# Turned queries of an attention kernel in a new order: rope rows, swaps, rotations, low parts and latents at other steps

## The chip, the core and the metric

The kernel runs on one core of a Trainium2 chip as one program. The metric is the device time of one execution in microseconds (us). The engines are TensorE (PE), VectorE (DVE), ScalarE (ACT), GpSimd (POOL) and SyncE (SP, which here issues the DMA transfers). Each works through its own list of instructions in order and waits on semaphores for the others.

## The reference, cut to what matters

The input is 8 sequences of 512 tokens with 256 features. After a layer norm, an attention with low-rank latents and a mixture of 8 expert feed-forwards are computed from the same normed tokens, and the output is `x + s * silu(ffn)`. The attention has 16 heads:

```
q_a = xn @ q_a_w.T;  q = rmsnorm(q_a, q_a_ln_w) @ q_b_w.T        # per head 128 nope + 64 rope
kv_a = xn @ kv_a_w.T;  c_kv, k_rope = kv_a[:64], kv_a[64:]
kv = rmsnorm(c_kv, kv_a_ln_w) @ kv_b_w.T                          # per head 128 k_nope + 128 v
q_rope = q_rope * cos + rotate_half(q_rope) * sin                 # k_rope likewise
scores = (q_nope @ k_nope.T + q_rope @ k_rope.T) * 192 ** -0.5    # causal
s = (softmax(scores) @ v) @ o_w.T
```

## The kernel before, in words

The kernel has a front (norm, experts, weights, the first batch's latents and the queries of its first two pairs of heads) and then `attend`, which this change is about. The key up-projection is folded into the query weights, so a head's query and key are 128 wide: 64 latent and 64 rope numbers. All products are made in single precision from a high and a low part, as three matmuls: high x high, high x low, low x high.

`attend` is a list of 512 steps, written out by hand. Step `s` is one score tile of 128 queries: batch `s // 64`, head `s // 4 % 16`, tile `t = s % 4`, with `(t + 1) * 128` keys. Two heads make a pair of eight steps; pair `n` starts at step `8n`. Every engine runs over the same steps and does, in each, what constants put there:

- PE makes the scores of the step (line 306, or line 1408 for `t = 0`, which takes the query unsplit). Every eighth step it projects a pair's output (line 1427), at `s % 4 == 1` it mixes a head's values (line 1448), and at the end of a step it makes that step's jobs: `rope` and `nope` (the query matmuls of a pair, five each, line 334), `mixedT` (transposes), and in each batch four `latent` and four `flip` jobs that prepare the next batch. Two score banks let PE run at most two steps ahead of DVE's row maxima. The jobs share three work banks in turn.
- DVE takes the row maxima of the step's scores (line 1312, "probs"), then the low parts of the previous step's jobs, the scaling of a latent (`scale_queries`), the low part of a query (`query_lo`, line 300), the normalisation of a mixed head (lines 1331, 1334), and the low part of the softmax in two pieces, 768 and 512 wide, at `s % 4` of 2 and 3 (line 1343).
- ACT makes the exponentials of the step before (line 1261), copies the jobs out of the work banks (`copy_rope`, `copy_nope`, latents, flips, mixed rows), makes the high part of a query (`query_hi`, line 295) and of the softmax (line 1275).
- POOL rotates the rope rows of a pair (`rotate`, lines 276 and 277: rows times cosine, swapped rows times sine), adds them into the turned query `qt` (`add_rotated`, lines 286 and 288), and for each latent takes the root (`root`, lines 219 and 221) and norms it (`normed`, lines 240 to 257). Twice a batch it adds the residual (line 1220).
- SP swaps the halves of the rope rows by four DMAs a pair (`swap_rope_rows`, line 268), turns the high and the low softmax of each head by DMA transposes (lines 1169 and 1175), and loads tokens, gates and residuals.

Before the change a pair's rope job stands 18 steps ahead of its scores and its nope job 10, so in every pair both jobs of two different pairs fall on the same step, the sixth. `rotate` is three steps behind the rope job, `add_rotated` one behind the nope job. The high part of the first head is at `8n - 5` and of the second at `8n - 1`, their low parts one step later each. Rope rows, swapped rows and turned queries have two buffers, one for each parity of the pair: ACT's copy of a rope job waits until the pair two before is added up. Latents are made at steps 9, 17, 25, 33 of a batch's 64, flips at 21, 29, 37, 41, and DVE scales a latent's queries two steps behind it.

Of the kernel before, what the change touches and what calls it, by code (L numbers as in the profile page):

```python
# [29 lines left out]
P = 128  # L30
# [27 lines left out]
LAG_H, LAG_L = (4, 5), (6, 7)  # L58

MIXED_TURN, PROJECT = 20, 24  # L60
LATENT_STEPS, FLIP_STEPS = (9, 17, 25, 33), (21, 29, 37, 41)

LAG_Q = 2


ROPE_STEP, NOPE_STEP, LAG_ROTATE, LAG_ADD = -18, -10, 3, 1

QUERY_H, QUERY_L = (-5, -5), (-4, -4)
TANH_STEP, GATE_STEPS, OUT_STEPS = 44, (46, 50), (17, 18)

BY_TENSOR, BLOCKS = 2, ((0, 3), (3, 6), (6, 10))
# [187 lines left out]
    engine.wait_ge(keep["s_latents_split"], done + 1)  # L259


def swap_rope_rows(sp, keep, copied, n):

    sp.wait_ge(*copied)
    half = ROPE // 2
    for first in range(0, P, ROPE):
        for a, b in ((first, first + half), (first + half, first)):
            sp.dma_start(keep["rope_swap"][a:a + half, n % 2, :], keep["rope_rows"][b:b + half, n % 2, :]) \  # L268
                .then_inc(keep["s_swapped"][n % 2], 16)


def rotate(engine, keep, n):

    rows, swap = keep["rope_rows"][:, n % 2, :], keep["rope_swap"][:, n % 2, :]
    engine.wait_ge(keep["s_swapped"][n % 2], 4 * 16 * (n // 2 + 1))
    engine.tensor_tensor(rows, rows, keep["cos_turned"][:, :], ALU.mult)  # L276
    engine.tensor_tensor(swap, swap, keep["sin_turned"][:, :], ALU.mult).then_inc(keep["s_query_products"], 1)  # L277


def add_rotated(engine, keep, copied, n):  # L280


    rows, swap, qt = keep["rope_rows"][:, n % 2, :], keep["rope_swap"][:, n % 2, :], keep["qt"]
    engine.wait_ge(*copied)
    engine.wait_ge(keep["s_query_products"], n + 1)
    engine.tensor_tensor(qt[KV_LORA:, n % 2, 0, :], rows[KV_LORA:], swap[KV_LORA:], ALU.add)         .then_inc(keep["s_first_turned"], 1)  # L286
    engine.wait_ge(keep["s_first_turned"], n + 1)
    engine.tensor_tensor(qt[0:ROPE, n % 2, 1, :], rows[0:ROPE], swap[0:ROPE], ALU.add).then_inc(keep["s_queries_turned"], 1)  # L288
    engine.wait_ge(keep["s_queries_turned"], n + 1)
# [86 lines left out]
def front(nc, own, ctx, bank, keep, x, q_a_w, q_a_ln, q_b_w, kv_a_w, kv_a_ln, kv_b_w, o_w, b1, w1, w2, b2, cos_t, sin_t,  # L376
# [154 lines left out]
    def sync(sp):  # L531
# [66 lines left out]
        for e in range(EXPERTS):  # L598
            if e + 2 < EXPERTS:
                load_w1(e + 2)  # L600
            if e in (3, 4):
                load_pair(e + 3)
            if e == 4:
                load_first_tokens()
            if e in (0, 2):

                load_x(e + 4)
            if e < 3:
                load_pair(e + 2)
            if e in (0, 2):  # L610
                load_x(e + 5)
            if e in (1, 3, 5):
                store_tokens((e + 1) // 2)
            if e == 2:
                load_pair(5)
            if e == EXPERTS - 2:

                sp.wait_ge(s_w1s, FT * (EXPERTS - 1))
                for i, table in enumerate((cos_t, sin_t)):
                    rows = keep["rope_rows"][:, i, :].rearrange("p (t h f) -> p t h f", t=TILES, h=2)  # L620
                    for hh in range(2):
                        sp.dma_start(rows[:, :, hh, :], table.rearrange("(t p) f -> p t f", p=P)).then_inc(s_tables, 16)
            if e == EXPERTS - 1:
                swap_rope_rows(sp, keep, (s_work_hi, number["rope", 0] + 1), 0)

                sp.wait_ge(s_w1s, FT * EXPERTS)
                swap_rope_rows(sp, keep, (s_work_hi, number["rope", 1] + 1), 1)
            store_z(e)
            if e + 2 < EXPERTS:
                load_b2(e + 2)  # L630
                load_w2(e + 2)
            if e == 1:

                sp.wait_ge(s_work, number["down", 1] + 1)
                for table, values_of in ((keep["cos"], cos_t), (keep["sin"], sin_t)):
                    sp.dma_start(table[:, :, :], values_of.rearrange("(t p) f -> p t f", p=P)) \
                        .then_inc(keep["s_rope"], 16)
# [372 lines left out]
def attend(nc, own, ctx, bank, keep, xt_dram, z_dram, x, out):  # L1010
# [90 lines left out]

        return (s_work_hi, n + 1) if jobs[n][0] in BY_SCALAR else (s_work_free, freed[n])

    def head_of(s, steps):


        for hh, first in enumerate(steps):
            n, rest = divmod(s - hh * TILES - first, 2 * TILES)
            if rest == 0 and 1 <= n < BATCH * PAIRS:
                return n, hh  # L1110
        return None

    def keys_of(t):
        return (t + 1) * P
# [24 lines left out]
    def sync(sp):  # L1139
# [3 lines left out]

        def load_tokens(b, piece):

            sp.wait_ge(*((s_work, number["latent", b - 1, TILES - 1] + 1) if b > 1 else keep["first_latents"]))
            part, k = divmod(piece, KD)
            sp.dma_start(fp(xs[:, part, k, :]), xt_dram[:, part, k, b * SEQ:(b + 1) * SEQ]).then_inc(s_xs, 16)

# [1 line left out]
            first = b * SEQ + half * SEQ // 2  # L1151
            return of[first:first + SEQ // 2, :].rearrange("(t p) d -> p t d", p=P)

        def swap(n):

            if n < BATCH * PAIRS:
                swap_rope_rows(sp, keep, (s_work_hi, number["rope", n // PAIRS, n % PAIRS] + 1), n)

        for piece in range(2 * KD):
            load_tokens(1, piece)  # L1160
        sp.wait_ge(keep["s_zst"], 32 * EXPERTS)
        swap(2)
        for b in range(BATCH):
            for h in range(HEADS):
                n = HEADS * b + h
                if n < BY_DMA:
                    sp.wait_ge(s_mix, n + 1)
                    sp.wait_ge(s_hi, 2 * (n + 1))
                    sp.dma_start_transpose(turned[:, h % 4, 0:SPAN, :], split[:, h % 2, 0, :]) \
                        .then_inc(s_hi_turned[h % 2], 16)  # L1170
                    if n % 2 == 0:

                        swap(n // 2 + 3)
                    sp.wait_ge(s_lo, 4 + 2 * (n + 1))
                    sp.dma_start_transpose(turned[:, h % 4, SPAN:2 * SPAN, :], split[:, h % 2, 1, :]) \
                        .then_inc(s_lo_turned[h % 2], 16)
                if h in STORE_HEADS and b > 0:
                    half = STORE_HEADS.index(h)
                    sp.wait_ge(s_result, 2 * (b - 1) + half + 1)
                    sp.dma_start(half_rows(out, b - 1, half), gate[:, 2 * half:2 * half + 2, :]) \  # L1180
                        .then_inc(s_stored, 16)
                if h in GATE_HEADS:
                    half = GATE_HEADS.index(h)
                    if b > 0:
                        sp.wait_ge(s_stored, 32 * b)
                    sp.dma_start(gate[:, 2 * half:2 * half + 2, :], half_rows(z_dram, b, half)).then_inc(s_gate, 16)
                if h in TOKENS_HEADS and b + 2 < BATCH:
                    load_tokens(b + 2, TOKENS_HEADS.index(h))
                if h in RESIDUAL_HEADS:
                    half = RESIDUAL_HEADS.index(h)  # L1190
                    sp.wait_ge(s_gated, 2 * (b + 1))
                    sp.dma_start(aside[:, 2 * half:2 * half + 2, :], half_rows(x, b, half)) \
                        .then_inc(s_residual, 16)
# [5 lines left out]

    def gpsimd(pool):  # L1200
        for s in range(STEPS):
            for lag, of in ((LAG_ROTATE, "rope"), (LAG_ADD, "nope")):
                for n in at_step[s - lag] if s >= lag else []:
                    kind, b, at = jobs[n]
                    if kind == of == "rope":
                        rotate(pool, keep, PAIRS * b + at)
                    elif kind == of:
                        add_rotated(pool, keep, (s_work_hi, n + 1), PAIRS * b + at)
            for n in at_step[s]:
                kind, b, at = jobs[n]  # L1210
                if kind == "latent":
                    root(pool, keep, (s_work_hi, n + 1), TILES * b + at, at)
                    normed(pool, keep, TILES * b + at, b, at)
            b = s // UNITS
            if s % UNITS in OUT_STEPS and b > 0 and s < STEPS - 1:
# [65 lines left out]
    def vector(dve):  # L1281
# [22 lines left out]
        for s in range(STEPS):  # L1304
# [15 lines left out]
            if s >= LAG_Q:  # L1320
                for n in at_step[s - LAG_Q]:
                    if jobs[n][0] == "latent":
                        b, t = jobs[n][1:]
                        scale_queries(dve, keep, TILES * b + t, t)
            if head_of(s, QUERY_L):
                query_lo(dve, keep, *head_of(s, QUERY_L))
            h = mixing_at(s - 1)
            if h is not None:
                dve.wait_ge(s_mix, 4 + h + 1)
# [5 lines left out]
                                  heads[:, :, 0:KV_LORA],  # L1335
                                  inv_sums[:, h % 4, :].unsqueeze(2).to_broadcast([P, TILES, KV_LORA]),
                                  ALU.mult).then_inc(s_mix_free, 1)
            for part, cols in enumerate(PARTS):
                h = head_at(s, LAG_L[part])
                if h is not None and h < BY_DMA:  # L1340
# [24 lines left out]
    def tensor(pe):  # L1365
# [32 lines left out]
        for s in range(STEPS):  # L1398
            if s < UNITS * BATCH:
                b, h, t = s // UNITS, s // TILES % HEADS, s % TILES  # L1400
                n, hh = s // (2 * TILES), h % 2
                if t == 0:
                    pe.wait_ge(keep["s_queries_split"], 2 * n + hh + 1)
                pe.wait_ge(s_scores_free, s + 1)
                N = keys_of(t)
# [80 lines left out]
```

## Time and profile before

| | |
|---|---|
| time of three runs | 1134.81, 1136.31, 1144.88 us; median 1136.31 |
| the profiled execution | 1130.42 us, span 1128.6 us, mean granted TensorE clock 0.958 |
| busy in the span | PE 973.5, DVE 942.1, ACT 769.7, POOL 642.0 us |
| DMA | 163.80 MB, most of it on SP's queue (66.4% of 16 engines' span) |

An engine's busy time is the sum of its instructions. A matmul is counted longer than it holds the engine, since its end is modelled. "PE bank L306" in the chain or among the waits is a group by engine, written tile and line of the kernel; `a <- b` says that `a` waited for `b`. Idle time of an engine that others don't wait for costs nothing.

### The profile page before, as it was taken

Reading aid. Unit: us, or ns where it says so; the run is one execution under the profiler, and the core shown is the slowest. Engines: PE = TensorE matmul, PEld = TensorE weight load, DVE = VectorE, ACT = ScalarE, POOL = GpSimd, SP = SyncE. Lnnn points to the kernel's source line nnn. Section 1 sums busy time; section 2 is a strip of 40 time slices with the busy share of each in tenths; the row PEclk is TensorE's granted clock in tenths of the full one; section 3 lists DMA queues with packets and bytes.
Section 4 is the critical chain, followed back from the end, with each engine's and each line's share of the span. In section 5 each row is a group of like instructions: output and inputs, shape, how many; then the busy total and the mean of one; then the engine's idle time right before and its main releaser. Section 6 shows DMA issues by size and latency. Waiting matters only on the chain.

```text
span 1128.6 us, 25008 instructions
## 1 busy us (share of the span) xinstructions
PE 973.5 (86%) x8627; PEld 840.7 (74%) x8627; DVE 942.1 (83%) x2277; ACT 769.7 (68%) x1635; POOL 642.0 (57%) x689
## 2 busy tenths in 40 slices
PE   5999999996889888888788888888888898889887
PEld 4888889775777777777676776777777777777766
DVE  6978786565898789988887878888889797989997
ACT  3544555455787677777787767777777676778775
POOL 3334237248755785688467635874586467644640
PEclk9999999998999899999999889998999898999999
DMA  9577654135587577857776668567767684668684
GB/s 311 161 242 227 211 174 146 47 91 95 107 166 162 100 141 152 173 108 155 135 153 112 132 128 169 109 135 146 159 112 154 129 166 97 150 113 155 133 154 97
DMA packets 414926, 163.80 MB, mean 145 GB/s; under 512 B 348880, under 2 KB 400976, under 8 KB 414800
## 3 DMA queue, kind: packets, MB, share of 16 engines
q1 hardware_dynamic: 413888, 161.81, 66.4%
q8 instruction: 69, 1.13, 0.4%
q14 instruction: 57, 0.47, 0.1%
q10 hardware_dynamic: 912, 0.39, 0.1%
HBM read 46.01 MB, written 16.78 MB: 56 GB/s over the span
## 4 chain that ended last, share of the span: by engine, by line
PE 40%; DVE 16%; issue 8%; POOL 7%; ACT 5%; DMA 3%; SPq 2%; DVEq 0%; POOLq 0%; ACTq 0%
PE bank L306 13%; PE bank L334 11%; PE bank L1448 7%; DVE probs L1312 6%; DVE split L1343 5%; PE bank L1427 5%; DMA rope_swap<-rope_rows 3%; POOL rope_swap L277 2%; POOL rope_rows L276 2%; SPq L268 2%; DVE qt_l L300 2%; PE bank L1002 1%; PE bank L985 1%; POOL rms L221 1%; PE bank L1408 1%
## 5 line engine op out<-in xcount | busy, mean ns | idle before, releaser
L1261 ACT ACTIVATE probs<-probs,neg_max 128x128 f32<-128x128 f32 (+3 forms) x512 | 282.5, 560 | 134.7 <-DVE neg_max L1312 132.6
L1312 DVE CUSTOM_DVE_ANT_0 probs<-bank,mask 128x128 f32<-128x128 f32 (+3 forms) x512 | 247.7, 485 | 81.4 <-PE bank L306 76.6
L1343 DVE SCALAR_TENSOR_TENSOR split<-probs,split 128x768 f16<-128x768 f32 x252 | 262.3, 1041 | 0.0
L306 PE MATMUL bank<-keyt_h,qt_h 128*128 128x256 f32 (+2 forms) x384 | 154.4, 402 | 115.6 <-DVE neg_max L1312 114.9
L286 POOL TENSOR_TENSOR qt<-rope_rows,rope_swap 64x512 f32<-64x512 f32 x64 | 97.9, 1529 | 186.5 <-ACT qt L364 151.6
L1275 ACT ACTIVATE split<-probs 128x768 f16<-128x768 f32 x252 | 184.5, 732 | 0.0
L306 PEld LDWEIGHTS bank<-keyt_h,qt_h 128*128 128x128 f32 x384 | 75.6, 197 | 144.2 <-DVE neg_max L1312 139.5
L1448 PE MATMUL bank<-lat,turned 128*128 128x65 f16 (+1 forms) x3840 | 151.7, 200 | 2.1 <-issue 2.0
L276 POOL TENSOR_TENSOR rope_rows<-rope_rows,cos_turned 128x512 f32<-128x512 f32 x64 | 87.0, 1359 | 114.1 <-DMA rope_swap<-rope_rows 113.7
L1448 PEld LDWEIGHTS bank<-lat,turned 128*128 128x128 f16 x3840 | 136.1, 102 | 9.0 <-issue 3.0
L306 PE MATMUL bank<-keyt_l,qt_h 128*128 128x256 f32 (+2 forms) x384 | 134.0, 349 | 0.0
L306 PE MATMUL bank<-keyt_h,qt_l 128*128 128x256 f32 (+2 forms) x384 | 133.3, 347 | 0.0
L300 DVE TENSOR_TENSOR qt_l<-qt,qt_h 128x384 fp32r<-128x384 f32 x128 | 123.7, 967 | 0.0
L781 ACT ACTIVATE gelu<-bank,b1t 128x512 f32<-128x512 f32 x64 | 44.3, 692 | 108.9 <-PE bank L985 108.9
L277 POOL TENSOR_TENSOR rope_swap<-rope_swap,sin_turned 128x512 f32<-128x512 f32 x64 | 108.7, 1699 | 0.0
L334 PE MATMUL bank<-qlt_h,wq_h 128*128 128x512 f32 x256 | 107.3, 419 | 0.0
L658 POOL TENSOR_TENSOR w_l<-w_in,w_h 128x256 fp32r<-128x256 f32 x64 | 50.5, 795 | 99.5 <-ACT w_h L716 99.1
L288 POOL TENSOR_TENSOR qt<-rope_rows,rope_swap 64x512 f32<-64x512 f32 x64 | 103.4, 1615 | 5.0
L334 PE MATMUL bank<-qlt_h,wq_l 128*128 128x512 f32 x256 | 105.0, 410 | 0.0
L306 PEld LDWEIGHTS bank<-keyt_h,qt_l 128*128 128x128 f32 x384 | 76.2, 199 | 5.8
L306 PEld LDWEIGHTS bank<-keyt_l,qt_h 128*128 128x128 f32 x384 | 76.6, 200 | 2.7
L1002 PE MATMUL bank<-w_h,act_h 128*128 128x256 f32 x256 | 75.4, 295 | 3.3 <-DVE act_l L861 2.7
(146 smaller groups left out, 2395.8 us busy)
## 6 DMA issues: line engine op xcount, KB each, us to landing
w_in<-in_L_ffn_w SPq DMA_DIRECT2D x16, 1024.0 KB, 6.4
rope_swap<-rope_rows SPq DMA_DIRECT2D x256, 64.0 KB, 2.0
xs<-xt_scratch SPq DMA_DIRECT2D x28, 256.0 KB, 3.3
x_in<-in_L_attn_hidden_states SPq DMA_DIRECT2D x8, 512.0 KB, 5.0
z_scratch<-z SPq DMA_DIRECT2D x16, 256.0 KB, 3.3
gate<-z_scratch SPq DMA_DIRECT2D x16, 256.0 KB, 3.3
aside<-in_L_attn_hidden_states SPq DMA_DIRECT2D x16, 256.0 KB, 3.3
out<-gate SPq DMA_DIRECT2D x16, 256.0 KB, 2.8
```

The lines of the kernel that those rows point to most:

```text
L276: engine.tensor_tensor(rows, rows, keep["cos_turned"][:, :], ALU.mult)
L277: engine.tensor_tensor(swap, swap, keep["sin_turned"][:, :], ALU.mult).then_inc(keep["s_query_products"], 1)
L286: engine.tensor_tensor(qt[KV_LORA:, n % 2, 0, :], rows[KV_LORA:], swap[KV_LORA:], ALU.add) .then_inc(keep["s_first_turned"], 1)
L288: engine.tensor_tensor(qt[0:ROPE, n % 2, 1, :], rows[0:ROPE], swap[0:ROPE], ALU.add).then_inc(keep["s_queries_turned"], 1)
L300: dve.tensor_tensor(keep["qt_l"][:, n % 2, hh, :], keep["qt"][:, n % 2, hh, P:], fp(keep["qt_h"][:, n % 2, hh, :]), ALU.subtract).then_inc ...
L306: ins = pe.matmul(ps, a, w, start=(first and i == 0), stop=(last and i == 2))
L334: ins = pe.matmul(ps[:, :], w, a, start=(i == 0), stop=(i == len(pairs) - 1))
L1261: act.activation(span, span, ACT.Exp, scale=-1.0, bias=neg_max[:, t:t + 1]).then_inc(s_probs, 1)
L1275: act.activation(split[:, h % 2, 0, cols], probs[:, h % 2, cols], ACT.Copy, scale=P_SCALE) \
L1312: dve.tensor_tensor_reduce(out=probs[:, h % 2, home(t)], in0=score_bank[s % 2][:, 0:N], in1=mask[:, SEQ - N:SEQ], scale=-SCALE, scalar=-NE ...
L1343: dve.scalar_tensor_tensor(split[:, h % 2, 1, cols], probs[:, h % 2, cols], P_SCALE, split[:, h % 2, 0, cols], ALU.mult, ALU.subtract).the ...
L1448: ins = pe.matmul(mix_home(h)[:, t * LW:t * LW + wide], turned[:, h % 4, part * SPAN + START[t] + k, :], lat[:, row, of, 0:wide], start=(k ...
```

## The change

The rope job goes four steps forward, from 18 to 22 steps ahead of the pair's scores. `rotate` and `add_rotated` are no longer tied to the jobs but stand at steps `8n - 12` and `8n - 8`, and each gets a wait for a low part of an earlier pair's queries on DVE (`rotate` of pair `n` for the second low part of pair `n - 2`, `add_rotated` for the first of pair `n - 1`). High and low parts of a head `h` go to steps `4h - 3` and `4h - 1`, the low part behind the normalisation of a mixed head in DVE's order; PE waits for the low part at `t = 1` only, and for the turned query at `t = 0`. SP issues the swap of a pair in two pieces of two DMAs, at two heads. Latents, flips and the scaling get new steps, and the norming of a latent waits, from the third batch on, until the batch two before is mixed. The second batch's tokens are loaded in the front.

```diff
-LATENT_STEPS, FLIP_STEPS = (9, 17, 25, 33), (21, 29, 37, 41)
-LAG_Q = 2
-ROPE_STEP, NOPE_STEP, LAG_ROTATE, LAG_ADD = -18, -10, 3, 1
-QUERY_H, QUERY_L = (-5, -5), (-4, -4)
+LATENT_STEPS, FLIP_STEPS = (5, 13, 21, 29), (19, 27, 35, 39)
+LAG_Q = 3
+ROPE_STEP, NOPE_STEP, ROTATE_STEP, ADD_STEP = -22, -10, -12, -8
+QUERY_H, QUERY_L = -3, -1
...
-def swap_rope_rows(sp, keep, copied, n):
+def swap_rope_rows(sp, keep, copied, n, heads=(0, 1)):
     sp.wait_ge(*copied)
     half = ROPE // 2
-    for first in range(0, P, ROPE):
+    for first in (ROPE * hh for hh in heads):
...
 def rotate(engine, keep, n):
+    if n >= 2:
+        engine.wait_ge(keep["s_queries_split"], 2 * (n - 1))
     engine.wait_ge(keep["s_swapped"][n % 2], 4 * 16 * (n // 2 + 1))
...
 def add_rotated(engine, keep, copied, n):
     engine.wait_ge(*copied)
     engine.wait_ge(keep["s_query_products"], n + 1)
+    if n >= 2:
+        engine.wait_ge(keep["s_queries_split"], 2 * (n - 1) + 1)
...
             if e == EXPERTS - 1:
                 swap_rope_rows(sp, keep, (s_work_hi, number["rope", 0] + 1), 0)
+                sp.wait_ge(*keep["first_latents"])
+                for stored in s_xt:
+                    sp.wait_ge(stored, 16 * 2 * KD * TILES // 2)
+                for part in range(2):
+                    for k in range(KD):
+                        sp.dma_start(fp(xs[:, part, k, :]), xt_dram[:, part, k, SEQ:2 * SEQ]).then_inc(s_xs, 16)
                 sp.wait_ge(s_w1s, FT * EXPERTS)
                 swap_rope_rows(sp, keep, (s_work_hi, number["rope", 1] + 1), 1)
...
-    def head_of(s, steps):
-        for hh, first in enumerate(steps):
-            n, rest = divmod(s - hh * TILES - first, 2 * TILES)
-            if rest == 0 and 1 <= n < BATCH * PAIRS:
-                return n, hh
-        return None
+    def head_of(s, first):
+        h, rest = divmod(s - first, TILES)
+        return divmod(h, 2) if rest == 0 and 2 <= h < HEAD_COUNT else None
+    def pair_at(s, first):
+        n, rest = divmod(s - first, 2 * TILES)
+        return n if rest == 0 and 2 <= n < BATCH * PAIRS else None
...
-        for piece in range(2 * KD):
-            load_tokens(1, piece)
         sp.wait_ge(keep["s_zst"], 32 * EXPERTS)
-        swap(2)
+        for n in (2, 3):
+            swap(n)
...
                     sp.dma_start_transpose(turned[:, h % 4, 0:SPAN, :], split[:, h % 2, 0, :]) \
                         .then_inc(s_hi_turned[h % 2], 16)
-                    if n % 2 == 0:
-                        swap(n // 2 + 3)
+                    if n % 2 == 0 and n >= 2:
+                        swap(n // 2 + 3, (1,))
                     sp.wait_ge(s_lo, 4 + 2 * (n + 1))
                     sp.dma_start_transpose(turned[:, h % 4, SPAN:2 * SPAN, :], split[:, h % 2, 1, :]) \
                         .then_inc(s_lo_turned[h % 2], 16)
+                    if n % 2 == 1:
+                        swap((n + 7) // 2, (0,))
...
     def gpsimd(pool):
         for s in range(STEPS):
-            for lag, of in ((LAG_ROTATE, "rope"), (LAG_ADD, "nope")):
-                for n in at_step[s - lag] if s >= lag else []:
-                    kind, b, at = jobs[n]
-                    if kind == of == "rope":
-                        rotate(pool, keep, PAIRS * b + at)
-                    elif kind == of:
-                        add_rotated(pool, keep, (s_work_hi, n + 1), PAIRS * b + at)
+            n = pair_at(s, ROTATE_STEP)
+            if n is not None:
+                rotate(pool, keep, n)
+            n = pair_at(s, ADD_STEP)
+            if n is not None:
+                add_rotated(pool, keep, (s_work_hi, number["nope", n // PAIRS, n % PAIRS] + 1), n)
             for n in at_step[s]:
                 kind, b, at = jobs[n]
                 if kind == "latent":
                     root(pool, keep, (s_work_hi, n + 1), TILES * b + at, at)
+                    if b >= 2:
+                        pool.wait_ge(s_mix, 4 + HEADS * (b - 1))
                     normed(pool, keep, TILES * b + at, b, at)
...
     def vector(dve):
-            if head_of(s, QUERY_L):
-                query_lo(dve, keep, *head_of(s, QUERY_L))
             h = mixing_at(s - 1)
             if h is not None:
...
+            if head_of(s, QUERY_L):
+                query_lo(dve, keep, *head_of(s, QUERY_L))
             for part, cols in enumerate(PARTS):
...
     def tensor(pe):
                 if t == 0:
+                    pe.wait_ge(keep["s_queries_turned"], n + 1)
+                elif t == 1:
                     pe.wait_ge(keep["s_queries_split"], 2 * n + hh + 1)
```

## Rows read from the trace of the kernel before

**Rows 1.** The page's busy times of each engine, share of span, instructions

```profile
PE 973.5 (86%) x8627; PEld 840.7 (74%) x8627; DVE 942.1 (83%) x2277; ACT 769.7 (68%) x1635; POOL 642.0 (57%) x689
```

**Rows 2.** Windows by batch: length, busy of PE, PEld, DVE, ACT, POOL; clock, DMA, GB/s

```profile
686.00:797.00 111.00, 94.93 (x911) 81.88 (x911) 96.65 (x242) 83.48 (x177) 72.39 (x75) 0.95 0.73 141
...
908.00:1021.00 113.00, 97.02 (x909) 83.89 (x908) 98.08 (x242) 83.00 (x176) 70.53 (x75) 0.92 0.68 127
1021.00:1114.00 93.00, 80.89 (x842) 68.56 (x841) 87.03 (x218) 72.31 (x137) 41.71 (x27) 0.98 0.78 145
```

**Rows 3.** Timeline of VectorE: start, us, instruction; row maxima that open four pairs

```profile
686.54 0.29 DVE L1312 CUSTOM_DVE_ANT_0 probs<-bank,mask 128x128 f32<-128x128 f32 x1
...
698.65 0.29 DVE L1312 CUSTOM_DVE_ANT_0 probs<-bank,mask 128x128 f32<-128x128 f32 x1
...
757.64 0.29 DVE L1312 CUSTOM_DVE_ANT_0 probs<-bank,mask 128x128 f32<-128x128 f32 x1
...
796.95 0.29 DVE L1312 CUSTOM_DVE_ANT_0 probs<-bank,mask 128x128 f32<-128x128 f32 x1
```

**Rows 4.** Waits of the whole span: total us, times, longest

```profile
PEld bank L306 <- DVE neg_max L1312: 139.5, 99, 5.2
...
POOL rope_rows L276 <- DMA rope_swap<-rope_rows: 113.7, 58, 15.1
...
DVE q_lat L228 <- POOL rms L221: 34.6, 24, 7.0
```

**Rows 5.** The chain that ended last, through one pair: start, us, what

```profile
688.10 0.62 PE bank L306 x3
...
692.05 0.62 PE bank L306 x3
...
694.25 2.33 PE bank L334 x10
...
697.50 1.43 PE bank L1427 x12
```

**Rows 6.** Timeline of VectorE and GpSimd in a pair without latents

```profile
677.16 1.28 POOL L276 TENSOR_TENSOR rope_rows<-rope_rows,cos_turned 128x512 f32<-128x512 f32 x1 [1.52 <-DMA rope_swap<-rope_rows]
...
677.79 1.48 DVE L1343 SCALAR_TENSOR_TENSOR split<-probs,split 128x768 f16<-128x768 f32 x1
...
678.41 1.99 POOL L277 TENSOR_TENSOR rope_swap<-rope_swap,sin_turned 128x512 f32<-128x512 f32 x1
...
679.79 1.15 DVE L1343 SCALAR_TENSOR_TENSOR split<-probs,split 128x512 f16<-128x512 f32 x1
...
681.19 0.55 DVE L300 TENSOR_TENSOR qt_l<-qt,qt_h 128x384 fp32r<-128x384 f32 x1
681.66 0.42 DVE L1312 CUSTOM_DVE_ANT_0 probs<-bank,mask 128x256 f32<-128x256 f32 x1
...
683.63 0.95 DVE L1343 SCALAR_TENSOR_TENSOR split<-probs,split 128x768 f16<-128x768 f32 x1
...
685.82 0.69 DVE L1343 SCALAR_TENSOR_TENSOR split<-probs,split 128x512 f16<-128x512 f32 x1
```

**Rows 7.** The page's costliest groups: busy, mean ns of one, idle before

```profile
L1343 DVE SCALAR_TENSOR_TENSOR split<-probs,split 128x768 f16<-128x768 f32 x252 | 262.3, 1041 | 0.0
...
L300 DVE TENSOR_TENSOR qt_l<-qt,qt_h 128x384 fp32r<-128x384 f32 x128 | 123.7, 967 | 0.0
```

**Rows 8.** Timeline around two latents, GpSimd and VectorE

```profile
253.45 1.29 POOL L276 TENSOR_TENSOR rope_rows<-rope_rows,cos_turned 128x512 f32<-128x512 f32 x1 [15.09 <-DMA rope_swap<-rope_rows]
...
263.15 0.32 DVE L228 TENSOR_SCALAR q_lat<-raw,rms 128x192 f32<-128x192 f32 x1 [6.99 <-POOL rms L221]
...
704.09 0.81 POOL L219 TENSOR_SCALAR rms<-mean_sq 128x2 f32<-128x2 f32 x1
...
709.28 0.31 POOL L257 TENSOR_TENSOR lat<-values,lat 128x64 f16<-128x64 f32 x1
```

**Rows 9.** Waits of SP's queue between 195 and 300 us

```profile
SPq L268 <- POOL w_l L658: 6.3, 1, 6.3
```

More of the change, by code:

```diff
@@ L1144, in load_tokens @@
         def load_tokens(b, piece):
-            sp.wait_ge(*((s_work, number["latent", b - 1, TILES - 1] + 1) if b > 1 else keep["first_latents"]))
+            sp.wait_ge(s_work, number["latent", b - 1, TILES - 1] + 1)
             part, k = divmod(piece, KD)
@@ L1152, in half_rows, with swap @@
             return of[first:first + SEQ // 2, :].rearrange("(t p) d -> p t d", p=P)
-        def swap(n):
+        def swap(n, heads=(0, 1)):
             if n < BATCH * PAIRS:
-                swap_rope_rows(sp, keep, (s_work_hi, number["rope", n // PAIRS, n % PAIRS] + 1), n)
-        for piece in range(2 * KD):
-            load_tokens(1, piece)
+                swap_rope_rows(sp, keep, (s_work_hi, number["rope", n // PAIRS, n % PAIRS] + 1), n, heads)
         sp.wait_ge(keep["s_zst"], 32 * EXPERTS)
-        swap(2)
+        for n in (2, 3):
+            swap(n)
         for b in range(BATCH):
```

## The prediction

> **What bounds the kernel now.** I read the busy times first, then a table by batch, the waits, the chain of waits through an undisturbed pair, and single instructions there. Busy times [rows 1]: TensorE (PE) 973.5, VectorE (DVE) 942.1, ScalarE (ACT) 769.7, GpSimd (POOL) 642.0 of 1128.6 us. None fills the span, so the time lies in how they wait for each other. Attention runs from about 243 to 1114. A middle batch takes 111 us with PE 94.9 and DVE 96.7 busy. The last batch, which prepares no latents, takes 93 [rows 2].
>
> The starts of score steps [rows 3] split batch 4 by pairs of heads (eight steps each). Pair 0 takes 686.54 to 698.65, 12.1 us. Pairs 1 to 4, which carry the next batch's latents, take 59.0 together, 14.7 each. Pairs 5 to 7 take 39.3, 13.1 each.
>
> The waits [rows 4] give three leads. PE's weight loads stood idle for the scores' release by DVE 139.5 us in 99 places, 1.41 each. DVE stood idle 34.6 us for the roots that GpSimd makes for the query latents. GpSimd stood 113.7 us for rope swaps.
>
> The chain through a pair [rows 5] shows the first lead. From 692.05 PE is the chain: scores, mixing, the ten matmuls of nope and rope in one piece of 2.33, the scores, the projection of 1.43. Before that, from 688.72 (688.10 + 0.62) to 692.05, DVE is the chain: row maxima of step 2 mod 4, mixing, the 768-wide low split, row maxima of step 3. PE has about 1.3 of work there (two score tiles and the four transposes) in 3.3 us.
>
> Single instructions [rows 6] show why DVE is slow there. A 768 split takes 0.95 alone, but 1.48 when it starts 0.63 after a GpSimd rotation. GpSimd's next one starts at 678.41 and takes 1.99 rather than 1.28. A low part of queries takes 0.55 alone. So whichever engine starts first makes the other wait. Over the run [rows 7] splits take 262.3 where 126 x (0.95 + 0.69) would be 206.6, and low parts 123.7 where 128 x 0.55 would be 70.4: 109 us of DVE time.
>
> The root stall [rows 8]: at 253.45 GpSimd starts a rotation after 15.09 idle for the swap. The latent's root is behind it in GpSimd's order, and DVE stands 6.99 until 263.15 for that root.
>
> **The change part by part**, against the profiled execution (1130.4; the median of the runs is 1136.3, 5.9 above it).
>
> 1. Rope goes from step 6 of a pair to step 2 (-18 to -22), nope stays at 6. The burst of ten matmuls loses five, 2.33 / 2 = 1.17, and they land in the stretch where PE waits 1.41 for DVE. ACT's copy goes along and ACT is 83.5 of 111 busy [rows 2]. Price: -1.17 for each of the 62 rope jobs in attention, -72.
>
> 2. The low part goes from step 0 to step 3 mod 4, straight ahead of the scores that need it (only t = 1 waits for it now; t = 0 waits for the turned queries). In the odd head of a pair PE already waits there, so it puts +0.47 (start to next start) into the wait, once a pair. In the even head the projection's 1.43 covers it; with that cover gone it would be 0.47 more. Against this stands the 768 split in the same wait: uncontended it is 0.53 shorter (1.48 - 0.95). Taken as 0, with ends of -30 (all contention on the path gone as well: 0.47 x 64) and +30.
>
> 3. GpSimd's rotation starts after one low part and its addition after the other. Behind a low part DVE issues the 512 split at once (0.69), so GpSimd's first operation waits for it, and both operations (2 x 1.28) end some 3.3 us after the low part. DVE then does row maxima of steps 0, 1 and 2 (they read PSUM) and the mixing before its next 768 split. From the 512 split of 679.79 to the 768 split of 683.63 are 3.84 us [rows 6]; without the low part (0.47) and the 0.46 by which that 512 split was held up, 2.9 are left, or somewhat more where DVE waits for PE. The two fit, with a few tenths lacking at most. This is what frees DVE, and its worth is already in step 2.
>
> Against this the rule of the Trainium skill, SBUF — State Buffer, "Who interferes with whom", speaks: two-input instructions of VectorE and GpSimd share a pair of ports that the first to issue holds for a whole instruction. The rows above agree. By it the order at the low part's end decides: should GpSimd win, the sum would change sign (the slower rival).
>
> 4. Latents at 5, 13, 21, 29 and the scaling a step later. The root is now behind a rotation whose swap was issued six steps before, no longer three, so the 34.6 us go, but for some 4 (an estimate) at the start, where the swap still comes after the last z store on SP. Price -30; ends 0 and -34.
>
> 5. New queues. (a) GpSimd's root and norming take 5.5 us for a latent (704.09 to 709.59 [rows 8]) and come between rotation and addition. In pairs with latents the addition starts some 3 us late, meets the 768 split (0.8 lost) and the low part (0.5 lost): +1.3 for pairs 2 to 4 of seven batches and pair 1 of the first, 22 x 1.3 = 29. (b) Norming of a batch's first latent now waits for a mixing at step 9, with the latent made at step 5. Behind it stands the addition, and behind that ACT's copy of the rope rows two pairs on, which waits until the buffer is free. ACT then holds the exponentials and the copy for DVE's mixed rows: about 3.3 in pair 1 of six batches, 20. Ends for (a) and (b) together: 0, as ACT has room, and 90, if the whole 3 us reach the path in each of 28 pairs.
>
> 6. On SP: four swap issues become two and two, same count, and they no longer wait for ACT. The loads of the second batch's tokens go before the second swap, where SP stood 6.3 for GpSimd [rows 9], enough for four issues. 0. Transposes on SP still have six steps until mixing.
>
> Sum: -72 + 0 - 30 + 49 = -53, so 1130.4 - 53 = 1077 for such an execution. Setting half of the 5.9 on top, **1080**.
>
> The granted clock was 0.95 in batch 4 and 0.98 in the last batch [rows 2], which has no root stall: stretches at 1.2 GHz are fewer there. By the Trainium skill, TensorE: Matmul & The Clock Gate, "HAM oscillation", waits of PE lower its clock; so fewer waits would give back, by the difference of the two rows, 0.03 x 95 x 7 = 20 us more. This is an estimate, and I take 0: two batches with the same stalls stand at 0.95 and 0.92 [rows 2], as far apart.
>
> **The rivals.**
> - *GpSimd wins behind the low part* (slower). Place: the 512 split right after it. Each would wait 1.28, row maxima of the next step with it, and scores two steps on: about 1.25 a pair, 80 in all, from the point at which the release reaches GpSimd before DVE starts its split. -53 + 80 = +27: 1150 to 1170. Against it: DVE starts the next instruction before the low part's recorded end (681.19 to 681.66 for one of 0.55).
> - *The rope copy's wait binds in every pair* (no change). The addition ends about when the rope matmuls do; only two row buffers exist. If it ends 1 us later, ACT hands on 1 us in 62 pairs: -53 + 62 = +9, 1130 to 1145. For it: GpSimd's operations reach 1.99. Against: ACT is idle a quarter of the time.
> - *Latent pairs cost their upper end*: +90 in place of 49, 1105 to 1122.
> - *Freed DVE time also pays* and ACT hides step 5: 1035 to 1055.
> - *It doesn't do what it says*: GpSimd is so late that its operations fall on the splits as before. That gives step 4 alone, about 1110 to 1125, and shares the third rival's chance.
>
> **How the numbers follow.** Forecast (1055 to 1105) 0.58; freed DVE time 0.12; latent pairs or unchanged collisions 0.11; rope copy 0.10; GpSimd first 0.07; 0.02 beyond. Range 1035 to 1122: it leaves out the last three. A measurement here can tell 1% (11 us) from no change. Faster 0.81, within 1% 0.11, slower 0.08.
>
> **What would show it.** Low parts near 0.55 and splits near 0.95 and 0.69 (step 3). Pairs 5, 6, 7 and 0 near 11 us, the matmul burst 1.17 (step 1). No idle of DVE for the roots (step 4). In pairs 1 to 4, an ACT wait of the rope copy for GpSimd's addition, largest in pair 1 (step 5). It is wrong if 512 splits grow to about 1.9, if ACT waits for additions in pairs without latents, or if PE's wait for DVE merely moves to the low part.

## The result, and the profile after

The changed kernel took 1062.0 us (median of 4, 1061.0 to 1062.4) against 1135.6 before (1133.4 to 1144.9): a ratio of 0.934, 95% interval 0.928 to 0.939, or 73.5 us less. The forecast was 1080, with 1055 to 1105 as the likeliest case's own range.

The page's busy times, for the row of [rows 1]. VectorE (DVE) lost 75 us of busy time with the same instructions, TensorE (PE) 37:

```profile
PE 936.3 (88%) x8627; PEld 816.9 (77%) x8627; DVE 867.1 (82%) x2277; ACT 755.9 (71%) x1635; POOL 618.3 (58%) x689
```

Windows on batch 4, batch 6 and the last batch, with the columns of [rows 2]. A middle batch now takes 102 us instead of 111, and the granted clock is 1.00 in both that are shown. The last batch gained only 1.2 us, at a clock of 0.94 against 0.98 before, though VectorE is busy 11 us less there:

```profile
649.00:751.30 102.30, 89.50 (x907) 77.58 (x905) 85.99 (x241) 81.03 (x175) 68.60 (x75) 1.00 0.79 151
853.00:954.80 101.80, 89.37 (x907) 77.57 (x907) 86.01 (x241) 81.03 (x175) 68.56 (x75) 1.00 0.76 142
954.80:1046.60 91.80, 81.43 (x844) 72.06 (x844) 76.08 (x220) 72.21 (x137) 39.24 (x28) 0.94 0.80 148
```

The row maxima that open batch 4's pairs 0, 1, 5 and the next batch, as in [rows 3]:

```profile
649.04 0.29 DVE L1331 CUSTOM_DVE_ANT_0 probs<-bank,mask 128x128 f32<-128x128 f32 x1
...
660.65 0.29 DVE L1331 CUSTOM_DVE_ANT_0 probs<-bank,mask 128x128 f32<-128x128 f32 x1
...
717.26 0.29 DVE L1331 CUSTOM_DVE_ANT_0 probs<-bank,mask 128x128 f32<-128x128 f32 x1
...
751.33 0.29 DVE L1331 CUSTOM_DVE_ANT_0 probs<-bank,mask 128x128 f32<-128x128 f32 x1
```

Pair 0 went from 12.1 to 11.6 us, pairs 1 to 4 together from 59.0 to 56.6, and pairs 5 to 7 from 39.3 to 34.1. So pairs 5 to 7 gained most, 1.7 us each; pair 0 and the pairs that carry latents gained half a microsecond each.

The page's costliest groups, for [rows 7]. "Collisions" are the time that splits and low parts take beyond their lone lengths, since VectorE and GpSimd hold each other up. The lone lengths come to 206.6 and 70.4, so 40 us of collisions are left of 109. Sorted by pairs, 38 of these 40 lie in pairs 1 to 4 of the batches and none in pairs 5 to 7:

```profile
L1362 DVE SCALAR_TENSOR_TENSOR split<-probs,split 128x768 f16<-128x768 f32 x252 | 236.1, 937 | 0.0
...
L307 DVE TENSOR_TENSOR qt_l<-qt,qt_h 128x384 fp32r<-128x384 f32 x128 | 80.7, 631 | 0.0
```

The timelines of VectorE and GpSimd in a pair without latents, for [rows 6] (VectorE first, then GpSimd):

```profile
737.10 0.95 DVE L1362 SCALAR_TENSOR_TENSOR split<-probs,split 128x768 f16<-128x768 f32 x1
...
738.58 0.55 DVE L307 TENSOR_TENSOR qt_l<-qt,qt_h 128x384 fp32r<-128x384 f32 x1
739.05 0.69 DVE L1362 SCALAR_TENSOR_TENSOR split<-probs,split 128x512 f16<-128x512 f32 x1
```

```profile
735.52 1.29 POOL L281 TENSOR_TENSOR rope_swap<-rope_swap,sin_turned 128x512 f32<-128x512 f32 x1
739.30 1.57 POOL L293 TENSOR_TENSOR qt<-rope_rows,rope_swap 64x512 f32<-64x512 f32 x1 [2.49 <-DVE qt_l L307]
740.95 1.29 POOL L295 TENSOR_TENSOR qt<-rope_rows,rope_swap 64x512 f32<-64x512 f32 x1
```

The addition is released by the low part at 739.13 (738.58 + 0.55) and starts at 739.30, when VectorE's 512 split has run since 739.05. GpSimd is the one that waits (1.57 instead of 1.29), and VectorE runs at its lone lengths. This is step 3 of the prediction as written, and it is so in all 44 releases in pairs 5 to 7: GpSimd starts 0.21 to 0.25 us after the 512 split.

The waits of the whole span, for [rows 4] (total, times, longest):

```profile
ACT rope_rows L365 <- POOL qt L295: 104.4, 28, 5.5
...
PEld bank L313 <- DVE qt_l L307: 91.7, 101, 2.9
...
DVE mt_l L1313 <- ACT mt_h L1270: 25.5, 8, 4.1
...
DVE qlt_l L377 <- ACT keyt_h L361: 20.2, 21, 1.1
...
POOL keys L241 <- PE bank L1469: 19.9, 6, 3.3
...
DVE q_lat L229 <- POOL rms L222: 1.5, 2, 0.9
```

PE's wait for DVE is now mostly one for the low part (91.7 us, and 10.5 for the row maxima), where it was one for the row maxima (139.5): it moved, which the prediction named as a sign of being wrong, but it also shrank. The root stall fell from 34.6 to 1.5. ScalarE's (ACT) wait for the addition, named in step 5, is there: 28 times, as many as there are latents, seven in each of pairs 1 to 4. In pairs 2 to 4 VectorE then waits for ScalarE's copies of the flips (20.2). The wait of the first latent's norming is there too, six times. In pair 1 of a batch the two add up; the timelines of GpSimd, ScalarE and VectorE there:

```profile
560.39 0.88 POOL L241 TENSOR_SCALAR keys<-raw,rms 128x64 f32<-128x64 f32 x2 [3.32 <-PE bank L1469]
```

```profile
567.42 0.58 ACT L365 COPY rope_rows<-bank 128x512 f32<-128x512 f32 x1 [5.48 <-POOL qt L295]
```

```profile
569.64 0.69 DVE L1313 TENSOR_TENSOR mt_l<-bank,mt_h 128x512 fp32r<-128x512 f32 x1 [4.12 <-ACT mt_h L1270]
```

Norming waits 3.32 for the mixing, the addition behind it ends at 567.33, the rope copy has waited 5.48 for that, and VectorE 4.12 for the mixed rows behind the copy.

### The profile page after: what moved, and what is told of

Its sections match the earlier page's. It is cut to its first block and busy times, and to the rows that moved or that the text cites. A ratio compares the mean times of both kernels' runs of the same rounds, so it can differ in the third digit from the quotient of the medians.

```text
span 1060.6 us, 25165 instructions
## 1 busy us (share of the span) xinstructions
PE 936.3 (88%) x8627; PEld 816.9 (77%) x8627; DVE 867.1 (82%) x2277; ACT 755.9 (71%) x1635; POOL 618.3 (58%) x689
## 5 line engine op out<-in xcount | busy, mean ns | idle before, releaser
L1331 DVE CUSTOM_DVE_ANT_0 probs<-bank,mask 128x128 f32<-128x128 f32 (+3 forms) x512 | 243.7, 486 | 76.3 <-PE bank L313 71.3
L1362 DVE SCALAR_TENSOR_TENSOR split<-probs,split 128x768 f16<-128x768 f32 x252 | 236.1, 937 | 0.0
L293 POOL TENSOR_TENSOR qt<-rope_rows,rope_swap 64x512 f32<-64x512 f32 x64 | 106.3, 1661 | 106.7 <-DVE qt_l L307 104.3
L313 PEld LDWEIGHTS bank<-keyt_h,qt_h 128*128 128x128 f32 x384 | 73.0, 190 | 108.2 <-DVE qt_l L307 91.7
L280 POOL TENSOR_TENSOR rope_rows<-rope_rows,cos_turned 128x512 f32<-128x512 f32 x64 | 98.8, 1543 | 97.2 <-DVE qt_l L307 78.5
L1469 PE MATMUL bank<-lat,turned 128*128 128x65 f16 (+1 forms) x3840 | 141.6, 194 | 2.9 <-issue 2.4
L1469 PEld LDWEIGHTS bank<-lat,turned 128*128 128x128 f16 x3840 | 126.7, 98 | 9.9 <-issue 4.8
L365 ACT COPY rope_rows<-bank 128x512 f32<-128x512 f32 x64 | 37.4, 585 | 126.0 <-POOL qt L295 104.4
L341 PE MATMUL bank<-qlt_h,wq_h 128*128 128x512 f32 x256 | 104.3, 407 | 12.7 <-DVE keyt_l L379 8.0
L341 PE MATMUL bank<-qlt_h,wq_l 128*128 128x512 f32 x256 | 101.1, 395 | 0.0
L295 POOL TENSOR_TENSOR qt<-rope_rows,rope_swap 64x512 f32<-64x512 f32 x64 | 87.9, 1373 | 5.0
L281 POOL TENSOR_TENSOR rope_swap<-rope_swap,sin_turned 128x512 f32<-128x512 f32 x64 | 83.4, 1303 | 0.0
L307 DVE TENSOR_TENSOR qt_l<-qt,qt_h 128x384 fp32r<-128x384 f32 x128 | 80.7, 631 | 0.0
```

Source lines behind the costliest of these rows:

```text
L307: dve.tensor_tensor(keep["qt_l"][:, n % 2, hh, :], keep["qt"][:, n % 2, hh, P:], fp(keep["qt_h"][:, n % 2, hh, :]), ALU.subtract).then_inc ...
L313: ins = pe.matmul(ps, a, w, start=(first and i == 0), stop=(last and i == 2))
L341: ins = pe.matmul(ps[:, :], w, a, start=(i == 0), stop=(i == len(pairs) - 1))
L1331: dve.tensor_tensor_reduce(out=probs[:, h % 2, home(t)], in0=score_bank[s % 2][:, 0:N], in1=mask[:, SEQ - N:SEQ], scale=-SCALE, scalar=-NE ...
L1362: dve.scalar_tensor_tensor(split[:, h % 2, 1, cols], probs[:, h % 2, cols], P_SCALE, split[:, h % 2, 0, cols], ALU.mult, ALU.subtract).the ...
L1469: ins = pe.matmul(mix_home(h)[:, t * LW:t * LW + wide], turned[:, h % 4, part * SPAN + START[t] + k, :], lat[:, row, of, 0:wide], start=(k ...
```

## The experiments

Each of the first runs makes one part alone in the kernel before, or takes one out of the changed kernel. The third buffers go beyond the change.

**The rope job alone**, in the kernel before.

```diff
-ROPE_STEP, NOPE_STEP, LAG_ROTATE, LAG_ADD = -18, -10, 3, 1
+ROPE_STEP, NOPE_STEP, LAG_ROTATE, LAG_ADD = -22, -10, 7, 1
```

> The kernel before with one part of the change alone: the rope job four steps sooner, the rotation left at its step (7 steps behind the job instead of 3). By the prediction's steps 1 and 4 (the burst of ten matmuls is split and its half falls into PE's wait; the swap has time, so the root is no longer behind a late rotation) it takes nearly all of the gain though the collisions of GpSimd and VectorE stay (some 100 us of low parts and splits above their lone lengths): 1045 to 1080 us, root stall under 10 us. Rival, that the order behind the low parts is what pays: 1110 to 1130 us.

Measured: 1107.8 us, ratio 0.977 (0.970 to 0.985), some 28 us less. That is outside the range by steps 1 and 4, and just under the rival's. The groups and the root stall of this run:

```profile
L1343 DVE SCALAR_TENSOR_TENSOR split<-probs,split 128x768 f16<-128x768 f32 x252 | 285.7, 1134 | 0.0
...
L300 DVE TENSOR_TENSOR qt_l<-qt,qt_h 128x384 fp32r<-128x384 f32 x128 | 123.9, 968 | 0.1
```

```profile
DVE q_lat L228 <- POOL rms L221: 39.8, 23, 5.6
```

Collisions rose by 23 us (285.7 against 262.3), and the root stall stayed. SP takes a pair's swap at a fixed place in its order, behind a head's high transpose, so a sooner rope job did not make the swap much sooner: only SP's wait for the rope copy, 63.7 us in 56 places before, is gone. Taken alone, step 1 gives far less than its price, and step 4's mechanism does not come with the rope job.

**The rope job put back**, in the changed kernel.

```diff
-ROPE_STEP, NOPE_STEP, ROTATE_STEP, ADD_STEP = -22, -10, -12, -8
+ROPE_STEP, NOPE_STEP, ROTATE_STEP, ADD_STEP = -18, -10, -12, -8
```

> The changed kernel with the rope job put back to 18 steps ahead, all else as changed. By step 1 the burst of ten matmuls is back, up to 1.17 us in 62 pairs (+72), less what ACT's wait for GpSimd's addition cost in the pairs with latents (the rope copy then comes four steps after the addition): 1080 to 1115 us, pairs without latents near 12 us. Rival, that freed VectorE time made the gain: 1055 to 1068 us.

Measured: 1231.2 us, ratio 1.086. No theory had this. SP's queue shows why:

```profile
SPq L269 <- ACT rope_rows L365: 319.6, 62, 7.6
```

The new places of the swaps presuppose the sooner rope job. SP stands in front of the transposes until the rope copy comes, and PE, which mixes from what the transposes bring, stands 66.6 us in front of the mixing (4.8 in the changed kernel). On step 1 the run says nothing.

**The same with SP's swaps as before** (the edit above, and the swaps whole at every even head).

```diff
-                    if n % 2 == 0 and n >= 2:
-                        swap(n // 2 + 3, (1,))
+                    if n % 2 == 0:
+                        swap(n // 2 + 3)
...
-                    if n % 2 == 1:
-                        swap((n + 7) // 2, (0,))
```

> The changed kernel with the rope job 18 steps ahead again and SP's swaps whole and at the places that they had before, so that SP no longer stands in front of the transposes for the rope copy. Theory now: in pairs without latents VectorE is the bound, and only rotations kept between the low parts shorten it; the rope job's place matters once that is done. Then 1075 to 1100 us, low parts and splits within 50 us of their lone lengths. Rival (the rope job's place is the larger part, as step 1 had it): 1105 to 1130 us.

Measured: 1105.4 us (1097.5 to 1107.7), ratio 0.972 (0.966 to 0.978), at the border of the two expectations. The collisions are as the theory had them, 34 us, yet the time is at the low end of the rival's. With the rest of the change in place the rope job's move is worth 43 us, against 28 alone; the 43 are those of the job and of the swaps' new places together.

**GpSimd without its two waits.**

```diff
-    if n >= 2:
-        engine.wait_ge(keep["s_queries_split"], 2 * (n - 1))
...
-    if n >= 2:
-        engine.wait_ge(keep["s_queries_split"], 2 * (n - 1) + 1)
```

> The changed kernel without the two waits of rotation and addition for low parts (they guard no data: the addition's nope copy already waited for them). By step 3 GpSimd's operations fall on low parts and splits again (80 to 110 us above their lone lengths instead of 40) and pairs without latents go from 11.2 towards 12 us: 1075 to 1105 us. Rival, that DVE has time enough and the waits only hold GpSimd up: 1045 to 1062 us.

Measured: 1131.8 us, ratio 0.997 (0.994 to 1.001): without these two waits the change gives nothing. That is a larger loss than either expectation had. Its groups:

```profile
L1356 DVE SCALAR_TENSOR_TENSOR split<-probs,split 128x768 f16<-128x768 f32 x252 | 291.9, 1158 | 0.1
...
L301 DVE TENSOR_TENSOR qt_l<-qt,qt_h 128x384 fp32r<-128x384 f32 x128 | 112.4, 878 | 0.0
```

127 us of collisions, 87 more than with the waits. Now that a low part stands right in front of its scores, PE pays for its delays: PE's weight loads wait 134.3 us for it, against 91.7.

**Latents at their old steps.**

```diff
-LATENT_STEPS, FLIP_STEPS = (5, 13, 21, 29), (19, 27, 35, 39)
-LAG_Q = 3
+LATENT_STEPS, FLIP_STEPS = (9, 17, 25, 33), (21, 29, 37, 41)
+LAG_Q = 2
```

> The changed kernel with latents, flips and scaling at their old steps (9, 17, 25, 33; 21, 29, 37, 41; two steps behind). By step 5 the norming then comes after the addition and not before it, ACT's rope copy no longer waits 104 us in all, and the root stall doesn't come back, as the swap has time: 1035 to 1060 us. Rival, that the sooner latents themselves remove the root stall: 1080 to 1095 us with DVE idle some 30 us for the roots.

Measured: 1062.1 us, no difference. ACT's wait for the addition is gone (1.5 us left) and the root stall stays gone (2.6), so neither expectation holds in full: sooner latents are not what removes the root stall, and removing the rope copy's wait in this way gained nothing. Norming then stands between addition and rotation, and the latent's matmuls stand in the half of the pair in which VectorE waits for PE. DVE's row maxima waited 130.9 us for PE there, against 71.3, while the collisions fell to 22 us. That this pays the saving back is read from the waits, not tested.

**The high and low parts at their old places**, with GpSimd's waits kept.

```diff
-QUERY_H, QUERY_L = -3, -1
+QUERY_H, QUERY_L = -5, -4
...
-                if t == 0:
-                    pe.wait_ge(keep["s_queries_turned"], n + 1)
-                elif t == 1:
+                if t == 0:
                     pe.wait_ge(keep["s_queries_split"], 2 * n + hh + 1)
```

(`query_lo` stands ahead of the mixed head's normalisation again; the edit is to the changed kernel.)

> The changed kernel with high and low parts of the queries at their old places (4h - 5 and 4h - 4, ahead of the mixed head's normalisation, PE waiting for the low part at t = 0), the two waits of GpSimd kept. GpSimd is then released after row maxima 0 and has until the next 768 split only row maxima 1 and 2 and the mixing, some 1.5 to 2 us for its 2.6. Theory (the place of the low part, just ahead of the 512 split, opens the gap that the rotations need): 768 splits or low parts collide again, 60 us or more above their lone lengths, 1080 to 1110 us. Rival (any release by a low part will do, and the low part's new place only lengthens PE's wait by 0.47 a pair): 1035 to 1062 us.

Measured: 1108.9 us, ratio 0.974 (0.968 to 0.981). Its groups:

```profile
L1362 DVE SCALAR_TENSOR_TENSOR split<-probs,split 128x768 f16<-128x768 f32 x252 | 269.8, 1071 | 0.0
...
L307 DVE TENSOR_TENSOR qt_l<-qt,qt_h 128x384 fp32r<-128x384 f32 x128 | 109.6, 857 | 29.7 <-ACT qt_h L302 29.5
```

102 us of collisions, as the theory had it, though on the 512 splits and low parts rather than the 768 splits. GpSimd's waits were mostly satisfied early in this order (its additions waited for ACT's nope copy instead, 157.6 us), so they paced nothing.

**Rope job and rotation alone**, in the kernel before: the root stall without the rest.

```diff
-ROPE_STEP, NOPE_STEP, LAG_ROTATE, LAG_ADD = -18, -10, 3, 1
+ROPE_STEP, NOPE_STEP, LAG_ROTATE, LAG_ADD = -22, -10, 10, 1
...
-            for lag, of in ((LAG_ROTATE, "rope"), (LAG_ADD, "nope")):
+            n, rest = divmod(s + 12, 2 * TILES)
+            if rest == 0 and 2 <= n < BATCH * PAIRS:
+                rotate(pool, keep, n)
+            for lag, of in ((LAG_ADD, "nope"),):
```

> The kernel before with the rope job at 22 steps ahead and the rotation at 12 steps ahead (before: 18 and 15), additions, low parts and latents as before, no wait for low parts. The swap is then issued some seven steps before the rotation. Theory of step 4: the root stall (39.8 us with the rope job alone moved) falls under 10, and the time by 20 to 30 us against that run's 1107.8: 1078 to 1090 us. Rival, that the stall was not on the path and collisions set the time: 1100 to 1125 us.

Measured: 1073.9 us (1066.7 to 1078.2), ratio 0.943 (0.934 to 0.951), 34 us under the rope job alone and a little under the theory's range. The stall:

```profile
DVE q_lat L228 <- POOL rms L221: 7.2, 8, 4.4
```

Its collisions stay (289.3 and 122.5 us in the two groups, 135 us of collisions). The gain lies where the roots are: in batch 4 pairs 1 to 4 went from 58.7 to 51.6 us, and pairs 5 to 7 from 37.6 to 39.4. So the root stall was on the path nearly in full, and these two constants give five sixths of what the whole change gives.

**Third buffers: rope rows, then latents too.** A third buffer each for rope rows, swapped rows and, in the second run, latents, chosen by `n % 3` and `b % 3`.

```diff
+def rope_of(keep, name, n):
+    return keep[name + "_third"][:, :] if n % 3 == 2 else keep[name][:, n % 3, :]
...
-                act.wait_ge(keep["s_queries_turned"], pair - 1)
+                act.wait_ge(keep["s_queries_turned"], pair - 2)
...
-    rows, swap = keep["rope_rows"][:, n % 2, :], keep["rope_swap"][:, n % 2, :]
+    rows, swap = rope_of(keep, "rope_rows", n), rope_of(keep, "rope_swap", n)
```

> The changed kernel with a third buffer of rope and swapped rows, so that ACT's rope copy waits for the pair three before and not two before. By step 5 the 104 us of ACT's wait go and what they cost on the path (29 to 49 us in the sum): 1015 to 1040 us, pairs 1 to 4 of a batch near 12.5 us instead of 13.6 to 14.7. Rival, that in these pairs PE and VectorE take turns anyway, as with latents at their old steps, where this wait is gone and the time is the same: 1050 to 1062 us.

Measured: 1033.6 us, ratio 0.909 (0.905 to 0.913). Pairs 1 to 4 of batch 4 went from 14.7, 14.6, 13.6, 13.6 to 12.5, 14.8, 12.7, 12.7: pair 2 gained nothing. The rope copy's wait for the addition is gone, and with it VectorE's waits for ScalarE's mixed rows and flips. The collisions are not; they rose from 40 to 50 us.

```diff
-                    if b >= 2:
-                        pool.wait_ge(s_mix, 4 + HEADS * (b - 1))
+                    if b >= 3:
+                        pool.wait_ge(s_mix, 4 + HEADS * (b - 2))
```

> As the run with a third buffer of rope rows, and a third buffer of latents, so that norming a batch's first latent no longer waits for the mixing at step 9. By step 5 (b) pair 1 of six batches loses its extra wait: 6 to 20 us below the run with a third rope buffer alone. Rival, that the wait is hidden once the rope copy is free: equal within 3 us.

Measured: 1019.6 us, ratio 0.897 (0.893 to 0.901), another 14 us. The norming's wait (21.0 us with the third rope buffer alone) is gone. But pair 1, which was to gain, went only from 12.5 to 12.3 in batch 4; pair 2 went from 14.8 to 13.5 and pair 4 from 12.7 to 11.8. There the collisions fell, over the run from 20 to 13 us in pairs 2 and from 10 to 5 in pairs 4. How the sooner norming brings that about was not followed.

**Latents one step sooner on top.**

```diff
-LATENT_STEPS, FLIP_STEPS = (5, 13, 21, 29), (19, 27, 35, 39)
-LAG_Q = 3
+LATENT_STEPS, FLIP_STEPS = (4, 12, 20, 28), (19, 27, 35, 39)
+LAG_Q = 4
```

> As the run with both third buffers, and latents one step sooner (4, 12, 20, 28; scaling four steps behind, at the same step as before), so that their matmuls stand where PE waits for the low part of the odd head and not between mixing and nope. If PE's wait there is what VectorE leaves open: 28 x 0.5 to 0.9, 14 to 25 us below the run with both. Rival, that VectorE's row maxima of the next steps set the pace: equal within 5 us.

Measured: 1017.6 us (1017.1 to 1018.8), ratio 0.896 (0.892 to 0.899). Against 1018.1 to 1022.5 that is the rival's case. It has the lowest median of all, 44 us under the changed kernel.

## Why the prediction was right, and where its steps were not

The direction, the range and the chosen case held. The sum was 20 us short, and that it came so near is in part luck: two of its terms were far off in opposite directions. In this order of taking the parts, the runs give:

| step | predicted | measured | from |
|---|---|---|---|
| 1, rope job sooner | -72 | -28 | rope job alone |
| 4, root stall | -30 | -34 | rotation three steps later, on top |
| 5, rope copy waits for the addition | in 5b, for pair 1 only | +28 | third rope buffer |
| 5a, late addition collides | +29 | not timed; 38 us of VectorE's time | splits and low parts in pairs 1 to 4 |
| 5b, norming waits for the mixing | +20 | +14 | third latent buffer |
| 2 and 3, low parts and GpSimd between them | 0 (-30 to +30) | about -54 | the rest: 1062.0 - 1073.9 - 28 - 14 |
| sum | -53 | -74 | |

*Step 1* failed as a term that stands by itself. It put five matmuls into PE's wait for DVE and counted the whole 1.17 us in each pair. But that wait ends when DVE ends, and DVE filled its time with collisions. The row of before, and two of the rope job alone:

```profile
DVE probs L1312 <- PE bank L306: 76.6, 103, 2.2
```

```profile
PEld bank L306 <- DVE neg_max L1312: 140.3, 115, 5.3
...
DVE probs L1312 <- PE bank L306: 26.5, 36, 1.5
```

DVE's wait for PE fell by 50 us, its collisions rose by 23, and PE's weight loads still waited 140.3 us for DVE (139.5 before). A burst moved off the engine that is waited for in one half of the pair only pays what the other engine has left there.

In the other order the size of step 1 holds. Where the collisions are mostly gone and the rope job is at its old place (the run with the swaps as before, 34 us left), DVE waits for PE 80 us more than in the changed kernel (71.3):

```profile
DVE probs L1327 <- PE bank L313: 150.9, 162, 4.0
```

Moving the rope job, with the swaps, from there gives 43 us, although it brings with it the rope copy's wait, which that run does not have and which costs 28. Together that is some 71, an estimate from these runs. All else in the change gives only 30 us there (1135.6 - 1105.4), about what step 4 does alone. So steps 1 and 3 are not two terms of a sum: while either the burst or the collisions are left, they hide much of what removing the other is worth.

*Steps 2 and 3* had the mechanism right, in every release of the pairs without latents, and their price holds for one order only. I counted what the low part adds to PE's wait against what the 768 split loses, and called it even. Undoing either half in the changed kernel costs most of the gain: 70 us without GpSimd's waits, 47 with the high and low parts at their old places. The amount of collisions alone does not set the time: the run with rope job and rotation alone has 135 us of them at 1073.9 us, the one without GpSimd's waits 127 at 1131.8. The -54 is what remains after the other terms, so it includes the collisions of 5a, the latents' new steps and the swaps in two pieces. The latents' steps are worth nothing by themselves in the whole (1062.1 against 1062.0); the swaps in two pieces were not tried alone.

*Step 4* had the size right and the reason partly. It is the rotation's new step that keeps the root from standing behind a late swap. The sooner rope job alone left 39.8 us of the stall; with the rope job and the swaps back only 2.1 were left; and the latents' old steps did not bring it back (2.6).

*Step 5* came near in its total, 42 us for 49, and that is in part luck too. The links of (b) are there: the 3.3 us for pair 1 came out as a 4.12 us stall of DVE, and the pairs came out at 11.6, 14.7, 14.6, 13.6, 13.6. But the sum has the rope copy's wait for pair 1 only; it came in all 28 pairs behind a latent, and the third rope buffer puts 28 us on it. What (a) priced at 29 is another thing, the late addition's collisions. They came as well, most of them on the 512 split, stay with the third rope buffer, and what they cost in time was not measured.

*The rivals.* GpSimd never won behind a low part in a pair without latents. The rule of the Trainium skill, SBUF — State Buffer, "Who interferes with whom", that the first to issue holds the ports, worked for the change: VectorE's 512 split starts before GpSimd's release arrives, by 0.25 us in the lines above. In pairs 2 to 4 the late addition is still running when the 512 split comes, 21 times, and the split grows to 1.76 us, near the 1.9 that the prediction named as a sign of being wrong (GpSimd, then VectorE, in pair 2 of batch 4):

```profile
680.19 1.60 POOL L295 TENSOR_TENSOR qt<-rope_rows,rope_swap 64x512 f32<-64x512 f32 x1
```

```profile
680.58 1.76 DVE L1362 SCALAR_TENSOR_TENSOR split<-probs,split 128x512 f16<-128x512 f32 x1
```

The rope copy's wait bound in the 28 pairs behind a latent and not elsewhere.

*The clock* rose from 0.958 to 0.989. That is as the Trainium skill, TensorE: Matmul & The Clock Gate, "HAM oscillation", would have it where PE waits less. PE is busy 88% of the span here, 86% before. Over the kernels it does not order the times: 0.983 in the profiled execution without GpSimd's waits, of 1137.0 us, and 0.966 in that with the rope job back and the old swaps, of 1097.5. Among executions of the kernel before it goes with them roughly, from 1127.4 us at 0.964 to 1141.1 at 0.953; which of the two follows the other was not tested. How much of the 20 us that the sum lacked is due to the clock stays open.

## What to carry to other kernels

Where two engines block each other by instruction, pace the slower one by a semaphore that the faster one gives at the start of a stretch without such instructions. The release and the place of that instruction go together: with either one undone, most of the gain was gone. Work moved into one engine's wait gains no more than the engine that is waited for can spare, so take the collisions off that one as well, and try the parts in more than one order before pricing them one by one. A job made sooner can need a buffer more: the third buffers were worth 42 us, more than half of what the change itself gave.

## What the runs showed of the hardware

Nothing unexpected beyond the sizes. A two-input VectorE instruction that starts behind a GpSimd one ran up to 1.76 us instead of 0.69 in the changed kernel. GpSimd, released by the end of a low part, started 0.21 to 0.25 us after VectorE's next instruction, in all 44 releases of the pairs without latents. With the rope job at its old place, SP's wait in front of the transposes made 126 us of difference (1231.2 against 1105.4 with the old swaps), and no engine was busy for more than 84% of the span: in-order DMA issue can hold a kernel up while no engine is full.
